# A third row buffer, a bias carried in a weight row, and maps split straight from PSUM in the first pass of a linear-attention block

### Which function is being tuned?

```python
xn = layernorm(x)
q, k, v = xn @ Wq + bq, xn @ Wk + bk, xn @ Wv + bv       # 256 -> 1024, heads of 64
Q, K = elu(q) + 1, elu(k) + 1
KV = einsum('bshd,bshm->bhdm', K, v)
Z = 1 / (einsum('bshd,bhd->bsh', Q, K.sum(axis=1)) + EPS)
o = einsum('bshd,bhdm,bsh->bshm', Q, KV, Z).reshape(b, s, 1024)
y1 = layer_norm(xn + o @ Wo + bo, g1, be1)
s  = layer_norm(y1 + gelu(y1 @ W1 + b1) @ W2 + b2, g2, be2)
g  = silu(fp4_ffn(xn, w_gate, w_up, w_down))             # blockwise fp4 of xn, h and the weights
out = x + s * g
```

### What was edited?

- The rows of the first pass have three buffers for a group instead of two, and a group is loaded from two groups ahead, at the second tile of a group, not at the first.
- bv is loaded into the last row of Wv (which is not made less that row), where G's row of ones meets it; `bv_wo`, `bvwo`, its copies, and `m_out` are gone. `m_hi` (ACT) and `m_lo` (DVE) read the bank DN itself.
- `kv_map` computes each head's 64x64 map alone, the two heads of 128 columns in two column halves of the array (`tile_position`), in place of a 128x128 product of which the diagonal blocks were used.
- Subtracting the last row from Wk's second half and from Wq goes from POOL to DVE; POOL does Wv's two tiles later. The steps for maps, turns and quantisation are at other tiles, and DVE's weight steps come at the end of a tile (`late_dve`), behind its K work.
- One element of an ACT function is computed ahead of the first layer norm.

```diff
-        X = [sb(f"xa{i}", [128, 4, D], F32, A1) for i in range(2)]
+        X = [sb(f"xa{i}", [128, 4, D], F32, A1) for i in range(3)]
...
-        bvwo = sb("bvwo", [128, 8, D], F32, A2)
-        m32 = [sb(f"m32{i}", [128, 2, D], F32, A2) for i in range(2)]
...
-        mhl = [[sb(f"m{p}{i}", [128, 2 * D], F32R, A2) for p in "hl"] for i in range(2)]
+        mhl = [[sb(f"m{p}{i}", [128, 2 * D], F32R, A2) for p in "hl"] for i in range(4)]
...
-        small_pe = {7: 0, 8: 1, 9: 2, 10: 3}
-        turn_at = {14: 0, 15: 1, 16: 2, 17: 3, 30: 4, 31: 5, 32: 6, 33: 7, 42: 8, 43: 9, 44: 10, 45: 11}
-        quant_at = {10: 0, 12: 1, 26: 2, 28: 3}
+        turn_at = {14: 0, 15: 1, 16: 2, 17: 3, 30: 4, 31: 5, 33: 6, 43: 7, 45: 8, 46: 9, 47: 10, 49: 11}
+        quant_at = {10: 0, 11: 1, 26: 2, 27: 3}
         c_at = {t + 2: k for t, k in quant_at.items()}
-        t_at = {t + 3: k for t, k in quant_at.items()}
+        t_at = {t + 2: k for t, k in quant_at.items()}
+
+        kv_at, m_at = {3: 0, 5: 1}, {6: 0, 7: 1, 9: 2, 10: 3}
...
             def load_x(g):
-                if g >= 2:
-                    w.wait_ge(S["A_xn"], 4 * (g - 2) + 4)
-                    w.wait_ge(S["A_xT"], 2 * (g - 2) + 2)
-                    w.wait_ge(S["A_xh"], 4 * (g - 2) + 4)
-                    w.wait_ge(S["A_xl"], 4 * (g - 2) + 4)
-                e.dma_start(X[g % 2][:], src_t[g]).then_inc(S[f"x{g % 2}"], 16)
+                if g >= 3:
+                    w.wait_ge(S["A_xn"], 4 * (g - 3) + 4)
+                    w.wait_ge(S["A_xT"], 2 * (g - 3) + 2)
+                    w.wait_ge(S["A_xh"], 4 * (g - 3) + 4)
+                    w.wait_ge(S["A_xl"], 4 * (g - 3) + 4)
+                e.dma_start(X[g % 3][:], src_t[g]).then_inc(S[f"x{g % 3}"], 16)
...
+                if i % 4 == 2 and i // 4 + 2 < NG:
+                    load_x(i // 4 + 2)
...
-                    e.dma_start(wv_s[:], Wv.rearrange("(t p) n -> p t n", p=128)).then_inc(S["wv"], 16)
+
+                    wv_src = Wv.rearrange("(t p) n -> p t n", p=128)
+                    e.dma_start(wv_s[:, 0, :], wv_src[:, 0, :]).then_inc(S["wv"], 16)
+                    for p0, p1 in rows_of_16(127):
+                        e.dma_start(wv_s[p0:p1, 1, :], wv_src[p0:p1, 1, :]).then_inc(S["wv"], 16)
+                    e.dma_start(wv_s[127:128, 1, :], bv.unsqueeze(0)).then_inc(S["wv"], 16)
...
-                if i % 4 == 0 and 1 <= i // 4 and i // 4 + 1 < NG:
-                    load_x(i // 4 + 1)
...
-            def bv_wo(r):
-                w.wait_ge(S["A_bvm"], 3)
-                w.wait_ge(S["wv"], 48)
-                w.wait_ge(S["A_b1c"], 1)
-                w.wait_ge(S["A_bvc"], r)
-                for j in (2 * r, 2 * r + 1):
-                    last = e.matmul(DN[:, (j % 2) * D:(j % 2 + 1) * D], kvt[:, j, :], wo_s[:, j, :], start=True, stop=True)
-                last.then_inc(S["A_bvwo"], 1)
...
-                w.wait_ge(S["A_bvc"], 4)
+                w.wait_ge(S["A_b1c"], 1)
                 w.wait_ge(S["A_wTh"], n)
                 w.wait_ge(S["A_wTl"], n)
...
                 for j in range(4 * hf, 4 * hf + 4):
                     for kt in range(2):
-                        last = e.matmul(DN[:, (j % 4) * 128:(j % 4 + 1) * 128], wv_s[:, kt, j * 128:(j + 1) * 128],
-                                        gt[:, kt, j * 128:(j + 1) * 128], start=(kt == 0), stop=(kt == 1))
+                        for p in (0, 64):
+                            ch = slice(j * 128 + p, j * 128 + p + 64)
+                            o = (j % 4) * 128 + p
+                            last = e.matmul(DN[p:p + 64, o:o + 64], wv_s[:, kt, ch], gt[:, kt, ch], start=kt == 0, stop=kt == 1,
+                                            skip_group_check=True, tile_position=(0, p))
                 last.then_inc(S["A_kv"], 1)
             def m_map(b, r):
                 w.wait_ge(S["A_kvc"], 4 * b + 4)
+                w.wait_ge(S["wv"], 96)
                 if r:
-                    w.wait_ge(S["A_Mc"], 8 * b + 2 * r)
+                    w.wait_ge(S["A_ml"], 4 * b + r)
...
-                if b >= 0 and r in (3, 4):
-                    kv_map(b, r - 3)
-                if b >= 0 and 5 <= r <= 8:
-                    m_map(b, r - 5)
+                if b >= 0 and r in kv_at:
+                    kv_map(b, kv_at[r])
+                if b >= 0 and r in m_at:
+                    m_map(b, m_at[r])
...
-                w.wait_ge(S["A_Mc"], 2 * k + 2)
-                if k >= 2:
-                    w.wait_ge(*mst_done(k - 2))
-                e.activation(m_buf(b, r)[0], m32[r % 2][:].rearrange("p n d -> p (n d)"), ACT.Copy).then_inc(S["A_mh"], 1)
+                w.wait_ge(S["A_M"], k + 1)
+                if b:
+                    w.wait_ge(*mst_done(k - 4))
+                e.activation(m_buf(b, r)[0], DN[:], ACT.Copy).then_inc(S["A_mh"], 1)
...
-            def bvwo_out(r):
-                w.wait_ge(S["A_bvwo"], r + 1)
-                e.tensor_copy(bvwo[:, 2 * r:2 * r + 2, :], DN[:].rearrange("p (n d) -> p n d", n=2)).then_inc(S["A_bvc"], 1)
...
-            def m_out(b, r):
-                k = 4 * b + r
-                w.wait_ge(S["A_M"], k + 1)
-                w.wait_ge(S["A_bvc"], 4)
-                w.wait_ge(S["A_mh"], k - 1)
-                w.wait_ge(S["A_ml"], k - 1)
-                w.wait_ge(S["A_ks"], 5 * b + 1)
-                for j in (2 * r, 2 * r + 1):
-                    e.scalar_tensor_tensor(m32[r % 2][:, j % 2, :], bvwo[:, j, :], ksum[:, j:j + 1],
-                                           DN[:, (j % 2) * D:(j % 2 + 1) * D], ALU.mult, ALU.add).then_inc(S["A_Mc"], 1)
-
             def m_lo(b, r):
                 k, mo = 4 * b + r, m_buf(b, r)
-                w.wait_ge(S["A_Mc"], 2 * k + 2)
+                w.wait_ge(S["A_M"], k + 1)
                 w.wait_ge(S["A_mh"], k + 1)
-                e.tensor_tensor(mo[1], m32[r % 2][:].rearrange("p n d -> p (n d)"), f(mo[0]), ALU.subtract).then_inc(S["A_ml"], 1)
+                if b:
+                    w.wait_ge(*mst_done(k - 4))
+                e.tensor_tensor(mo[1], DN[:], f(mo[0]), ALU.subtract).then_inc(S["A_ml"], 1)
...
+            def wq_less(t):
+                rows = 127 if t else 128
+                wq_raw = raw2[0:rows, t * 1024:(t + 1) * 1024]
+                w.wait_ge(S["wqr"], 80)
+                e.tensor_tensor(wq_raw, wq_raw, wq_row[0:rows, :], ALU.subtract).then_inc(S["A_wq"], 1)
...
-                if i in t_at:
-                    quant_round(t_at[i])
-                if i - 1 in split_at:
-                    n = split_at[i - 1]
-                    m = W_LATER[n][3] // 2
-                    split_w(n, 0, m, 2 * m)
-                    split_w(n, m, 2 * m, 2 * m)
...
-                if b >= 0 and r in (4, 5):
-                    kv_out(b, r - 4)
-                if b >= 0 and 8 <= r <= 11:
-                    m_lo(b, r - 8)
-                if b >= 0 and 6 <= r <= 9:
-                    m_out(b, r - 6)
+                if b >= 0 and r - 1 in kv_at:
+                    kv_out(b, kv_at[r - 1])
+                if b >= 0 and r - 1 in m_at:
+                    m_lo(b, m_at[r - 1])
+
+            def late_dve(i):
+
+                if i in (1, 2):
+                    wq_less(i - 1)
+                if i in t_at:
+                    quant_round(t_at[i])
                 if i in quant_at:
                     quant_scale(quant_at[i])
+                if i in split_at:
+                    n = split_at[i]
+                    m = W_LATER[n][3] // 2
+                    split_w(n, 0, m, 2 * m)
+                    split_w(n, m, 2 * m, 2 * m)
...
             wk_less(0)
+            wk_less(1)
             wk_lo(0)
             xT_lo(0)
...
-            m_out(NB - 1, 0)
+            m_lo(NB - 1, 0)
             q_elu(0, 3)
-            m_lo(NB - 1, 0)
-            m_out(NB - 1, 1)
+            m_lo(NB - 1, 1)
             xq_lo(0, 0)
-            m_lo(NB - 1, 1)
             q_elu(0, 4)
-            m_out(NB - 1, 2)
+            m_lo(NB - 1, 2)
             q_elu(0, 5)
             x_round(0, 1)
-            m_lo(NB - 1, 2)
-            m_out(NB - 1, 3)
+            m_lo(NB - 1, 3)
...
-            def wk_less(half):
-                c, rt = half * 512, raw2.rearrange("p (t n) -> p t n", t=2)
-                w.wait_ge(S[f"wk{half}"], 64)
-                for t, rows in ((0, 128), (1, 127)):
-                    e.tensor_tensor(rt[0:rows, t, c:c + 512], rt[0:rows, t, c:c + 512], wk_row[0:rows, c:c + 512],
-                                    ALU.subtract).then_inc(S[f"A_wk{half}"], 1)
-
-            def wq_less(t):
+            def wv_less(t):
                 rows = 127 if t else 128
-                wq_raw = raw2[0:rows, t * 1024:(t + 1) * 1024]
-                w.wait_ge(S["wqr"], 80)
-                e.tensor_tensor(wq_raw, wq_raw, wq_row[0:rows, :], ALU.subtract).then_inc(S["A_wq"], 1)
-
-            def wv_less(t):
-                w.wait_ge(S["wv"], 48)
```

(121 more changed lines are left out.)

### What does the profiler show before the change?

The page is one execution under the profiler, slowest core; times in us unless marked ns, Lnnn a source line. Parts: engine busy times, 40 slices in busy tenths (PEclk is TensorE's granted clock), DMA queues, the critical chain, the costliest instruction groups (busy, mean ns, idle before and its releaser), DMA issues.

```text
span 1798.5 us, 30479 instructions
## 1 busy us (share of the span) xinstructions
PE 1706.8 (95%) x11091; PEld 1517.5 (84%) x11091; DVE 1339.3 (74%) x2733; ACT 969.0 (54%) x1756; POOL 706.3 (39%) x518
## 2 busy tenths in 40 slices
PE   6888989999999999999999999999999999999997
PEld 4667768787888989989898989999898989989896
DVE  5565665556586979788787979778797978879794
ACT  5445555565545464646555464645546464655543
POOL 4443352333313434343343444343443434334344
PEclk9899999999999999999999999999999999999998
DMA  5321212332220010020101011010101011010100
GB/s 176 102 84 55 96 58 73 106 103 88 106 83 1 1 48 20 29 97 1 48 1 48 1 48 60 39 48 2 48 1 47 23 75 48 1 48 1 48 1 24
DMA packets 65946, 89.33 MB, mean 50 GB/s; under 512 B 4211, under 2 KB 50439, under 8 KB 64774
## 3 DMA queue, kind: packets, MB, share of 16 engines
q1 hardware_dynamic: 65798, 87.39, 14.5%
HBM read 53.29 MB, written 34.08 MB: 49 GB/s over the span
## 4 chain that ended last, share of the span: by engine, by line
PE 72%; DVE 16%; issue 5%; ACT 3%; DMA 2%; POOL 1%; SPq 0%; DVEq 0%; POOLq 0%; ACTq 0%
PE QH L77 9%; PE QH L78 9%; PE QH L79 9%; PE AC L77 7%; PE AC L79 7%; PE AC L78 7%; PE GU L77 4%; PE GU L79 4%; PE GU L78 4%; PE QH L664 2%; PE DN L77 2%; PE DN L78 2%; PE DN L79 2%; PE TT L750 2%; DVE hb L1690 1%
## 5 line engine op out<-in xcount | busy, mean ns | idle before, releaser
L2296 POOL TENSOR_TENSOR hb<-hb,rs_h 128x704 f32<-128x704 f32 x64 | 89.1, 1392 | 325.4 <-DVE rs_h L1697 325.4
L1136 ACT ACTIVATE rh<-QH 128x512 fp32r<-128x512 f32 x256 | 150.4, 596 | 104.1 <-DVE QH L1825 102.5
L1840 DVE TENSOR_TENSOR rl<-QH,rh 128x512 fp32r<-128x512 f32 x128 | 85.1, 674 | 130.0 <-ACT rh L1136 102.4
L77 PE MATMUL GU<-wgh,xqh 128*128 128x352 f32 x448 | 148.9, 332 | 6.8 <-DVE hb L1690 5.3
L2301 POOL TENSOR_TENSOR hb<-hb,sn_h 128x704 f32<-128x704 f32 x64 | 89.1, 1392 | 164.4 <-DVE hb L1702 164.4
L1572 DVE SCALAR_TENSOR_TENSOR u<-ex,QH 128x512 f32<-128x512 f32 x128 | 84.9, 682 | 87.5 <-ACT ex L1070 87.0
L77 PE MATMUL AC<-w2h,rh 128*128 128x256 f32 x512 | 145.7, 285 | 0.0
L77 PE MATMUL AC<-Mh,rh 128*128 128x256 f32 x512 | 145.7, 285 | 0.0
L78 PE MATMUL GU<-wgl,xqh 128*128 128x352 f32 x448 | 145.4, 325 | 0.0
L79 PE MATMUL GU<-wgh,xql 128*128 128x352 f32 x448 | 145.3, 324 | 0.0
L79 PE MATMUL AC<-w2h,rl 128*128 128x256 f32 x512 | 144.7, 283 | 0.0
(11 more groups left out here) (226 smaller groups left out, 5708.6 us busy)
## 6 DMA issues: line engine op xcount, KB each, us to landing
xa<-in_L_attn_src SPq DMA_DIRECT2D x16, 512.0 KB, 4.8
xt_scratch<-xth SPq DMA_DIRECT2D x32, 256.0 KB, 4.9
xt_scratch<-xtl SPq DMA_DIRECT2D x32, 256.0 KB, 5.1
xb<-in_L_attn_src SPq DMA_DIRECT2D x16, 512.0 KB, 4.2
xnTh<-xt_scratch SPq DMA_DIRECT2D x32, 256.0 KB, 4.6
xnTl<-xt_scratch SPq DMA_DIRECT2D x32, 256.0 KB, 5.5
out<-x SPq DMA_DIRECT2D x16, 512.0 KB, 6.5
m_scratch<-mh SPq DMA_DIRECT2D x16, 256.0 KB, 2.4
```

The lines of the kernel that those rows point to most:

```text
L77: e.matmul(outp, lh, rh, start=start, stop=False, skip_group_check=check)
L1136: e.activation(RH[j % 4][:], src, ACT.Copy).then_inc(S[sem], 1)
L1840: e.tensor_tensor(RL[j % 4][:], QH[:, (j % 2) * 512:(j % 2 + 1) * 512], f(RH[j % 4][:]), ALU.subtract).then_inc(S["gel"], 1)
L2296: e.tensor_tensor(hb, hb, spread(rs_h[i % 2][:], 44), ALU.mult).then_inc(S["hin"], 1)
```

### How long did it take before?

| what | value |
|---|---|
| time, median of 3 runs (lowest to highest) | 1796.03 us (1794.95 to 1800.23) |
| the profiled execution: its time, its span | 1800.31 us, 1798.5 us |
| busy over the span: PE, DVE, ACT, POOL | 1706.8 us (95%), 1339.3 us (74%), 969.0 us (54%), 706.3 us (39%) |
| mean granted TensorE clock | 0.982 of full speed |
| PE busy from 25 to 120 us, clock | 82.46 of 95 us, 0.87 |
| PE busy from 120 to 240 us, clock | 109.40 of 120 us, 0.97 |
| PE busy from 240 to 486 us, clock | 232.21 of 246 us, 0.98 |
| PE busy from 525 to 1798 us, clock | 1236.64 of 1273 us, 0.99 |

### What was predicted before the run?

The prediction took TensorE to bound the kernel, busy for 1706.8 of 1798.5 us. Its terms, 8 + 9 + 5 + 4 - 3 = 23 us off, gave 1773 us, between 1759 and 1789 us.

### What happened to the run time?

The kernel after takes 1750.15 us (median of 4 runs, 1749.45 to 1750.24), the kernel before 1795.49 us on the same chip.

The account below looks back on a forecast made before the run.

Parts of the forecast that it names:

- The direction and most of the place: Whole kernel: faster by over 0.3% (chance 0.87), with the gain coming from the first 525 us.
- the term for the third row buffer: First 525 us: the third buffer takes the rows' loads off the chain, about 8 us of TensorE's time.
- The clock: First 525 us: fewer TensorE pauses should return some 4 us of clock.
- The weight steps: First 525 us: weight steps behind K's work and 32 m_out steps fewer return about a third of 28 us, 9 us.
- I count that even: K-V maps by head: twice the records at half the columns of 1.78 us a half, no gain or loss.
- The slow side of the forecast: K-V maps: 64-column products take double, 1.78 us more per half, late weight steps lengthen waits: about 1806 us; slower, chance 0.05.
- The bias product: First 525 us: bv x Wo goes from TensorE, 16 records at about 0.2 us and the waits between: 5 us.
- The 3 us to be given back: DVE's Wk and Wq subtraction during start-up, and products waiting for ACT then DVE after splitting M from DN: 3 us lost.

### Why was the prediction wrong?

**The direction and most of the place were right.** It said that the kernel would be faster, that TensorE bounds it, and that the gain would come before the second pass: 44 of the 50 us between the two profiled spans (1798.5 and 1748.4 us) lie in the first pass. Of the other 6 us, 3 are the maps of the last batch. The last 3 are in the second pass, where the prediction had put nothing.

**The size was wrong, and the step that failed is the term for the third row buffer.** The prediction gave the rows' loads 8 us of TensorE's time. Measured, the rows' loads are the main cause: with two buffers and the old place of the load put back, and all the rest of the change kept, the kernel took 1776.96 us against about 1749.8, so this part is worth 27 us. VectorE's wait for rows, 16.6 us before and 3.6 us after, was 30.6 us there. By the trace some 19 of the 27 us are TensorE's pauses and some 8 us slower matmuls, mostly the clock.

**Why the term was too small.** It was read from the wait as it stood before. But the wait depends on the rest of the change. The load stood in the issuing list behind weights' loads that themselves wait for VectorE's splits, so when the other parts let VectorE come 8.3 us sooner to the rows of the fourth group, these came only 2.9 us sooner, and the wait for them went from 5.2 to 10.6 us. Without the rows' part the others bring 19 us (1796.3 to 1777.0), with it the whole 46.

**"The third buffer takes the loads off the chain" was only half of the mechanism.** In the kernel before, moving the load ahead of the weights' loads, with two buffers, gave 9.7 us. In the kernel after, two buffers with the load first took 1765.2 us, and three buffers with the load in its old place 1770.8 us: 12 and 6 of the 27 us come back. The whole needs both, a free buffer and a place ahead of the weights' waits.

**The clock was mis-sized too.** The prediction counted 4 us. Over the first pass the 1536 matmuls of K and G and the product of be1 with W1, the same instructions in both kernels, took 13.0 and 3.2 us less, and the clock columns account for 13.5 us of that; pauses themselves shrank by 17.4 us. Behind most pauses of over 2 us came a stretch at clock 0.50 (1.2 GHz): behind one of 2.63 us at 129 us it was 3.4 us long, so 1.7 us were lost. Behind one of 3.84 us at 54 us it was 13 us, 6.83 of them in the product of be1 with W1; with the load moved up in the kernel before, that pause was 1.15 us and the stretch at half clock 3.4 us. From 25 to 120 us the granted clock went from 0.87 to 0.96, and to 0.95 with nothing but the load moved up. The Trainium skill says under "TensorE: Matmul & The Clock Gate", Part 1: "the default state is throttled, and activity releases the throttle". The trace agrees as to the fall at a pause; the clock also fell at two places with hardly a pause or none, as the last section tells.

**The weight steps were sized well, but not by the waits that they were read from.** 9 us were forecast for VectorE's steps behind K's work and for 32 m_out steps fewer, as a third of TensorE's waits for u, the low half of K and turned weights. Putting the weight steps back ahead of K's work, with the rounding a tile later, cost 9.5 us (1759.34 us). But TensorE's wait for u hardly changed (10.6 us before, 10.8 after, 12.1 with the steps put back), the one for the low half of K went with the rows (8.7 us before, 2.4 with the load moved up), and the one for turned gate weights stayed at 2.4 us with the steps put back. What grew then was the wait for ACT's kah, from 2.1 to 8.1 us. So the near hit is in part luck.

**"I count that even" for the K-V maps was wrong.** From start to the next start a half in 16 records of 128 columns took 1.70 us, in 32 records of 64 columns 1.08 us, which makes 5.0 us for eight halves; the kernel with the old products took 1756.55 us, 6.8 us more, 1.7 us of it a stretch at half clock that is not shown to come from the maps. The slow side of the forecast, where twice the records take twice the time, did not come. The trace of before could have shown it: the products for the denominators, already in quarters of 32 columns, put 64 records into 1.96 us at 513.1 us. The Trainium skill has it under "TensorEngine Tiling (Array Packing)", When to Use Tiling: a left operand of at most 64 columns allows two column tiles. The trace agrees in direction, with a factor of 1.70 / 1.08 = 1.57 here, in full fp32.

**The bias product was sized about right, by the trace alone.** 5 us were forecast; its records took 3.7 us and TensorE waited 2.8 us inside it. **The 3 us to be given back** did not show as a sum: splitting M from the bank made one wait of 1.7 us at the start of the second pass, where the old form had one of 1.0 us. No run put back by themselves the bias product, the turns' and quantisation's old tiles, the subtractions on POOL, or the ACT element computed ahead.

### What carries over to other kernels?

Read for a late load where it stands in its issuing list and what the entries ahead of it wait for, and only then count buffers; a load on whose arrival an in-order engine will stand should be issued ahead of all that waits for that same engine. Don't size a wait from the trace of before alone when the same change also speeds up the engine that waits: the wait can grow by much of what that engine gains (here 5.4 of 8.3 us). And price a pause of TensorE with what the clock does behind it, read from the rows behind that pause.

### What had not been expected of the hardware

The clock also fell where TensorE had not paused. In the kernel after it ran 32 records of a single column (the product of be1 with W1, 46.8 to 50.3 us) and was then at 0.52 from 51 to 54 us; the whole stretch ahead shows it busy. The same came behind that product in the kernel with 128x128 maps (51.9 to 55.3 us), where it had not paused either:

```profile
41.00:50.00 9.00, 9.00 (x59) 8.00 (x57) 5.52 (x11) 5.22 (x8) 1.39 (x2) 1.00 0.73 234
51.00:54.00 3.00, 3.00 (x9) 2.37 (x8) 2.96 (x8) 1.21 (x2) 2.89 (x2) 0.52 0.00 0
```

The other place, with hardly a pause, is the sums of K for the last batch (16 records of two columns, with a wait of 0.35 us behind them). A stretch at half clock began right behind them in the kernel before (488.3 us), in the same with the load moved up (475.1), in the one with 128x128 maps (447.9) and in the one with two buffers and the load first (459.6), and in the other four kernels, the one after among them, it did not. What makes the clock fall at these places stays open.

Also open: a group of the second pass, in which no instruction was changed, takes 79.68 us after and 79.89 us before (from the fourth to the sixteenth load of its rows, 956.1 / 12 and 958.7 / 12). All five kernels made from the one after have 79.68 to 79.70 us, the one made from the one before 79.89 us. Over some 15 groups that is 3 us, half of the 6 us won behind the first pass. Some buffers lie elsewhere in SBUF in the kernels of the first kind; whether that is the cause wasn't tried.
